# Four graph-convolution passes: source tables scaled when they are written, all scans in one direction, bias inside the product, layernorm's last step on VectorE

**Profile.** The page is one execution under the profiler, slowest core; times in us unless marked ns, Lnnn a source line. Parts: engine busy times, 40 slices in busy tenths (PEclk is TensorE's granted clock), DMA queues, the critical chain, the costliest instruction groups (busy, mean ns, idle before and its releaser), DMA issues. The chain is left out here.

```text
span 9400.2 us, 136648 instructions
## 1 busy us (share of the span) xinstructions
PE 7196.1 (77%) x25919; PEld 4159.1 (44%) x25919; DVE 6318.6 (67%) x17950; ACT 4521.3 (48%) x9416; POOL 5835.3 (62%) x6504
## 2 busy tenths in 40 slices
PE   4556557999989999999899999978877667753332
PEld 3445553444444444444566666643333334431111
DVE  5777772222244445666799999988888889975554
ACT  3666663444434444555444444447763347742222
POOL 5777777777744444444455555557766556657777
PEclk7666668999999999999776776769985779975555
DMA  3333434555545554555222222228865569963332
GB/s 82 96 96 101 102 97 123 145 147 147 145 142 151 152 153 139 152 153 153 72 59 61 59 61 59 62 71 216 212 174 136 135 168 253 253 174 102 101 102 81
DMA packets 1710442, 1195.09 MB, mean 127 GB/s; under 512 B 311023, under 2 KB 1535212, under 8 KB 1710316
## 3 DMA queue, kind: packets, MB, share of 16 engines
q1 hardware_dynamic: 1554780, 956.15, 35.7%
q0 software_dynamic: 150528, 236.27, 10.7%
q10 hardware_dynamic: 5008, 1.32, 0.1%
HBM read 737.93 MB, written 464.93 MB: 128 GB/s over the span
## 5 line engine op out<-in xcount | busy, mean ns | idle before, releaser
L1427 PE MATMUL bank<-ident,gcn_summed 128*128 128x128 f32 (+1 forms) x1568 | 329.6, 349 | 1102.9 <-DVE gcn_summed L1577 1102.8
L1051 POOL DMA_INDIRECT conv_src_rows<-t_h,conv_at_src x784 | 808.3, 1031 | 305.9 <-issue 190.0
L1394 POOL DMA_INDIRECT gcn_src_rows<-t_x,gcn_at_src x784 | 810.7, 1034 | 238.9 <-issue 191.5
L1527 ACT ACTIVATE gcn_y<-bank,gcn_b 64x512 f32<-64x512 f32 (+1 forms) x392 | 268.4, 685 | 1300.4 <-PE bank L1465 1300.4
L1427 PEld LDWEIGHTS bank<-ident,gcn_summed 128*128 128x128 f32 (+1 forms) x1568 | 204.9, 163 | 1424.4 <-issue 1172.7
L1188 ACT ACTIVATE conv_phi<-bank,phi_b 128x512 f32<-128x512 f32 x588 | 404.0, 687 | 654.7 <-PE bank L1126 654.7
L692 PE MATMUL bank<-wskip,node_x1T 128*128 128x128 f32 x784 | 303.8, 491 | 506.1 <-ACT node_x1T L722 506.1
L1244 DVE SCALAR_TENSOR_TENSOR conv_hT<-bank,proj_b,conv_convT 128x512 f32<-128x512 f32 x98 | 73.6, 751 | 846.3 <-ACT conv_convT L1202 846.3
L1125 PE MATMUL bank<-conv_srcT,w_src 128*128 128x512 f32 x1176 | 606.8, 598 | 5.2 <-ACT conv_srcT L1163 3.9
L1126 PE MATMUL bank<-conv_ownT,w_own 128*128 128x512 f32 x1176 | 603.9, 595 | 0.0
L1110 PE MATMUL bank<-conv_mean,psi_w 128*128 128x512 f32 x1176 | 555.1, 594 | 2.6 <-ACT conv_convT L1202 2.6
(11 more groups left out here) (317 smaller groups left out, 20379.5 us busy)
## 6 DMA issues: line engine op xcount, KB each, us to landing
conv_inv<-inv_count SPq DMA_DIRECT2D x294, 256.0 KB
t_h<-node_h_rows SPq DMA_DIRECT2D x196, 256.0 KB
t_x<-node_x_rows SPq DMA_DIRECT2D x196, 256.0 KB, 3.7
t_h<-conv_rows SPq DMA_DIRECT2D x196, 256.0 KB
gcn_own_rows<-t_x SPq DMA_DIRECT2D x196, 256.0 KB
gcn_n_rows<-t_x SPq DMA_DIRECT2D x196, 256.0 KB
gcn_res_rows<-t_x SPq DMA_DIRECT2D x196, 256.0 KB, 3.6
node_x_rows<-x SPq DMA_DIRECT2D x98, 256.0 KB
```

The lines of the kernel that those rows point to most:

```text
L1051: pool.indirect_dma_start(rows_[:, j * D:(j + 1) * D], None, table[:, :], bass.IndirectOffsetOnAxis(ap=index[:, j:j + 1], axis=0))\
L1394: pool.indirect_dma_start(src_rows[s][:, j * wide:(j + 1) * wide], None, table[:, :], bass.IndirectOffsetOnAxis(ap=at_src[u8][:, j:j + 1], ...
L1427: last = pe.transpose(b_agg[0:wide, j * P:(j + 1) * P], summed[s][:, j * wide:(j + 1) * wide], c.ident[:, :])
```

**Timings so far.**

| what | value |
|---|---|
| median time of 3 runs | 9407.92 us |
| profiled execution, its own time | 9401.96 us |
| its span | 9400.2 us |
| mean granted TensorE clock | 0.807 of full |
| busy: TensorE, VectorE, ScalarE, GpSimd | 7196.1, 6318.6, 4521.3, 5835.3 us |
| stretch of the four passes, by the 200 us windows | about 6230 to 9390 us |
| own-row scan of pass 1 (64x512), x97 | 1264 ns |
| placement product of pass 0 (128x256), x98 | 416 ns |
| ScalarE's scale and shift of layernorm (128x128), pass 0 and 2, x784 | 490 ns |

**Task.**

```python
# layer 2 (weighted edges, 128 -> 64, 64 -> 64), layer 3 (unweighted, 128 -> 128 twice)
deg  = segment_sum(w, dst)                      # w = edge_weight, 1 for self loops; layer 3: all 1
dinv = where(deg > 0, rsqrt(deg), 0)
norm = dinv[src] * w * dinv[dst]                # self loops are appended for all nodes below 50000
out  = segment_sum((h @ W)[src] * norm[:, None], dst) + b

x1 = relu(conv(x, W1, b1)); x2 = relu(conv(x1, W2, b2))
x  = layernorm(x + concatenate([x1, x2], 1))    # layer 2
h  = relu(conv(x, W1, b1)); h = relu(conv(h, W2, b2))
x  = layernorm(x + h)                           # layer 3
```

**Change tried.**

- Table rows are stored already multiplied by the node's `dinv` (`x2s`, `y1s`, `x3s`, `z1s`), by an extra ScalarE step at the end of the attention and of pass 1, by a GpSimd product in pass 0 and by VectorE's placement product in pass 2. The unscaled rows needed for the residual go to `x2`, `x3` and `u1` in runs of one partition.
- In a pass the own rows are added without scaling; the source rows are multiplied by the edge weight in the weighted passes only.
- All passes scan backward, so pass 1 no longer scans its own rows; `x1` comes from `u1`. 
- The bias is a second matmul (one row of bias times a row of root degrees) into the product's accumulator; relu then reads it without bias. The remaining `dinv` factor is applied with the residual (four operations of 128x128).
- Layernorm: root with eps as its bias on ScalarE, reciprocal straight into the scale where there is no mask, and the last step (times scale, plus shift) on VectorE instead of ScalarE.
- The lane's rows are moved with four consecutive rows per partition, and the order of steps and the lags change in all engines' loops; many buffers go from four slots to two.

```diff
-        sp.dma_start(tiles(n_rows[s][:, :]), group_rows(table, NODE0, g))   # "(j p) f -> p j f"
+        sp.dma_start(tiles(n_rows[s][:, :]), node_rows(table, NODE0, g))    # "(p j) f -> p j f"
...
 # VectorE
-        dve.tensor_tensor(by_tile(own_scaled[s], wide), by_tile(own_rows[u], wide),
-                          over_features(self_norm[:, cols], wide), ALU.mult)
-        dve.tensor_tensor(by_tile(src_scaled[s], wide), by_tile(src_rows[u], wide),
-                          over_features(norm[:, cols], wide), ALU.mult)
-        dve.tensor_tensor(summed[s][:, :], src_scaled[s][:, :], own_scaled[s][:, :], ALU.add)
+        from_ = src_rows[u]
+        if weighted:
+            dve.tensor_tensor(by_tile(src_scaled[s], wide), by_tile(src_rows[u], wide),
+                              over_features(columns(e.w2, g), wide), ALU.mult)
+            from_ = src_scaled[s]
+        dve.tensor_tensor(summed[s][:, :], from_[:, :], own_rows[u][:, :], ALU.add)
...
-        if n == 1:
-            dve.tensor_tensor_scan(y[s][0:wide, flow], mask[s][0:wide, flow], b_own[0:wide, flow], ...)
...
-        dve.tensor_tensor(res[s][:, :], b_rows[:, :], res_rows[s][:, :], ALU.add)
+        for j in range(TILES):
+            dve.scalar_tensor_tensor(res[s][:, of], from_[:, of], columns(sum_scale, g, j),
+                                     res_rows[s][:, of], ALU.mult, ALU.add)
...
+        for j in range(TILES):
+            dve.tensor_scalar(into[:, of], from_[:, of], ln[s].scale[:, j:j + 1],
+                              ln[s].shift[:, j:j + 1], ALU.mult, ALU.add)
...
 # ScalarE
-        layernorm_apply(act, into, from_, ln[s % 2])
+        if n == 0:
+            act.copy(plain[s4][:, :], b_rows[:, 0:TILES * HID2])
+        if n == 1:
+            act.copy(tiles(both[s4][:, :])[:, :, HID2:D], by_tile(b_rows, HID2))
+            for j in range(TILES):
+                act.activation(scaled_rows[s][:, of], rows[s][:, of], ACT.Identity, scale=columns(e.dinv3, g, j))
...
 # TensorE
-        pe.matmul(b_product[out_at:out_at + out_wide, :], c.gcn_w[n][:, :], agg[s][0:wide, :], start=True, stop=True)
+        pe.matmul(b_product[0:out_wide, :], c.gcn_w[n][:, :], agg[s][0:wide, :], start=True, stop=False)
+        pe.matmul(b_product[0:out_wide, :], bias_row, degree[m][0:1, :], start=False, stop=True)
...
 # GpSimd, pass 0
+        pool.tensor_tensor(by_tile(rows[s], HID2), by_tile(plain[s], HID2),
+                           over_features(columns(e.y1_scale, g), HID2), ALU.mult)
...
 # attention, ScalarE
+        for j in range(TILES):
+            act.activation(x2s_rows[s][:, of], x2_rows[s][:, of], ACT.Identity,
+                           scale=e.dinv2[:, bass.ds(at(g) * TILES + j, 1)])
```

More of the change, by code:

```diff
@@ L157, in build @@
         c.gcn_b = [sb(f"gcn_b{n}", [P, 1]) for n in range(4)]
+        c.l2_row, c.l3_row1, c.l3_row2 = (sb(n, [P, D]) for n in ("l2_row", "l3_row1", "l3_row2"))
+        c.eps = sb("eps", [P, 1])
         e = Named()
@@ L396, in _ @@
                     sp.dma_start(linear(row), inv[:, n, :]).then_inc(S["stored"], 16)
-                sp.wait_ge(S["stored"], 16 * 7)
+                for n, row in enumerate((r.rdeg2, r.rdeg3)):
+                    sp.dma_start(linear(row), rdeg[:, n, :]).then_inc(S["stored"], 16)
+                sp.wait_ge(S["stored"], 16 * 9)
                 sp.wait_ge(S["loaded"], 16 * 6)
@@ L908, in edge_scalars @@
         line = [sb(f"line{n}", [QUARTER, 4, P]) for n in range(2)]
-        own = [sb(f"own{n}", [P, COLS]) for n in range(2)]
-        weight, weighted_src = sb("weight", [P, COLS]), sb("weighted_src", [P, COLS])
+        weight, above, below, squared2, squared3 = (sb(n, [P, COLS]) for n in
+                                                    ("weight", "above", "below", "squared2", "squared3"))
         with nc.Block() as block:
@@ L942, in _ @@
                 dve.wait_ge(S["turned"], 1)
-                for n in range(2):
-                    last = dve.tensor_copy(own[n][:, :], bank[n][:, 0:COLS])
+                for n, own in enumerate((e.dinv2, e.dinv3)):
+                    last = dve.tensor_copy(own[:, :], bank[n][:, 0:COLS])
                 link(last)
[L946 to L950, removed]
+                dve.tensor_scalar(above[:, :], e.dinv2[:, :], 0.0, None, ALU.is_gt)
+                dve.tensor_tensor(squared2[:, :], e.dinv2[:, :], e.dinv2[:, :], ALU.mult)
+                link(dve.tensor_tensor(squared3[:, :], e.dinv3[:, :], e.dinv3[:, :], ALU.mult))
+                dve.tensor_tensor(e.w2[:, :], weight[:, :], above[:, :], ALU.mult)
+                dve.tensor_tensor(e.y1_scale[:, :], squared2[:, :], e.is_start[:, :], ALU.mult)
+                dve.tensor_tensor(e.z_scale[:, :], squared3[:, :], e.is_start[:, :], ALU.mult)
+                link(dve.tensor_scalar(below[:, :], above[:, :], -1.0, 1.0, ALU.mult, ALU.add))
+                dve.tensor_tensor(e.out2[:, :], e.dinv2[:, :], below[:, :], ALU.add)
 def columns_of(table, g):
@@ L1271, in _, with gcn_pass @@
                 run_steps(dve, step, 4, 12, 5)
-def gcn_pass(nc, c, e, r, bank, n, table, src_rows_at, backward, out_table, residual_table, node_table):
-    final = residual_table is not None
+def gcn_pass(nc, c, e, r, t, bank, n, table, out_table, out):
+    final = n % 2 == 1
     lane = not final
     weighted = n < 2
+    to_output = n == 3
     wide = HID2 if n == 1 else D
     out_wide = HID2 if weighted else D
[L1283 to L1290, removed]
-    def at(g):
-        return GROUPS - 1 - g if backward else g
-    with ExitStack() as ctx:
[L1296 to L1301, removed]
@@ new lines, in gcn_pass, with columns @@
+    flow = slice(None, None, -1)
+    entry = slice(0, 1)
+    norm_lag = 2
+    bias_row = (c.l2_row[0:1, 0:HID2], c.l2_row[0:1, HID2:D], c.l3_row1[0:1, :], c.l3_row2[0:1, :])[n]
+    root_degree = r.rdeg2 if weighted else r.rdeg3
+    sum_scale = e.out2 if weighted else e.dinv3
+    residual_table = t.x2 if weighted else t.x3
+    def at(g):
+        return GROUPS - 1 - g
+    def columns(tile_scalars, g, j=None):
+        if j is None:
+            return tile_scalars[:, bass.ds(at(g) * TILES, TILES)]
+        return tile_scalars[:, bass.ds(at(g) * TILES + j, 1)]
@@ new lines, in gcn_pass, with sb @@
+    with ExitStack() as ctx:
+        S = named_semaphores(nc, ctx, f"gcn{n}", "staged src_scaled summed turned agg product y y_turned plain_rows rows residual "
+                             "stats moments root inverse scale shift normed scaled_rows out_staged "
+                             "n_turned n_xT n_hid n_y1T n_hid2 n_y2 n_y1_turned n_y1_rows n_sum n_sum_turned n_sum_rows",
+                             four_slots="gathered own_in mask_in degree_in plain_in res_in n_in "
+                             "stored plain_out n_y1_out n_out res_out scattered")
+        def sb(name, shape, dt=F32, slots=4):
@@ L1307, in gcn_pass @@
+        mask = sb("mask", [P, GROUP], BF16)
+        degree = sb("degree", [1, GROUP])
         at_src = sb("at_src", [P, TILES], I32, 8)
-        agg = sb("agg", [P, GROUP])
-        y, rows = (sb(m, [P, GROUP], slots=4) for m in ("y", "rows"))
+        agg, y = (sb(m, [P, GROUP], slots=2) for m in ("agg", "y"))
+        rows = sb("rows", [P, TILES * (D if final else out_wide)])
         if final:
-            res_rows, res = (sb(m, [P, GROUP], slots=4) for m in ("res_rows", "res"))
+            both, res_rows, res, scaled_rows = (sb(m, [P, GROUP]) for m in ("both", "res_rows", "res", "scaled_rows"))
@@ L1312, in gcn_pass @@
             at_out = sb("at_out", [P, TILES], I32, 8)
         else:
[L1314 to L1317, removed]
+            n_rows, n_y1_rows, n_sum_rows, n_new = (sb(m, [P, GROUP]) for m in "n_rows n_y1_rows n_sum_rows n_new".split())
@@ L1324, in by_tile @@
+        lane_at2 = HID2 if weighted else 0
+        lane_y2 = n_y if lane and weighted else n_y2 if lane else None
         def by_tile(ap, width):
@@ new lines, in step @@
+                    if g is not None and lane:
+                        s = (u - 7) % 4
+                        if weighted:
+                            wait_alone(sp, S["passed"], S["plain_rows"], g + 1)
+                            sp.dma_start(partition_runs(t.u1, at(g)), plain[s][:, :]).then_inc(S["plain_out"][s], 16)
+                        wait_alone(sp, S["passed"], S["rows"], g + 1)
+                        sp.dma_start(group_rows(out_table, 0, at(g)), by_tile(rows[s], out_wide)).then_inc(S["stored"][s], 16)
@@ new lines, in step @@
+                    g = live(i, 8)
+                    if g is not None and lane:
+                        s = u
+                        wait_alone(sp, S["passed"], S["normed"], g + 1)
+                        into = node_rows(t.x3s, NODE0, g) if weighted else node_rows(out, 0, g)
+                        sp.dma_start(into, tiles(n_new[s][:, :])).then_inc(S["n_out"][s], 16)
+                    if g is not None and n == 1:
+                        s = u
```

(158 more changed lines are left out.)

325 lines of the change are left out of this document (126 added, 199 removed).

**Effect.** New time over old: 0.9981, so close to no change.

The changed kernel takes 9391.07 us, the median of 16 runs (9386.94 to 9396.86), against 9408.6 us before (16 runs, 9398.77 to 9416.9): a ratio of 0.9981 with a 95% interval of 0.9974 to 0.9989. It is faster, by less than a quarter of the 83 us forecast.

The account below looks back on a forecast made before the run. VectorE was taken as fullest in the first three passes, GpSimd as the last's bound; 0.5 us x 98 groups in pass 1 plus 0.35 x 98 in pass 2 made 83 us less: 9325 us, range 9220 to 9430.

Parts of the forecast that it names:

- Pass 1, counted as 0.5 us x 98 groups less: Second graph-convolution pass: VectorE's saving with its shorter latency was to give 0.5 us in each of 98 groups.
- VectorE's savings, 0.5, 0.4 and 0.8 us a group in passes 0, 1 and 2: First three graph-convolution passes: VectorE's net saving a group after removed scalings, scan and placement product, less added small operations.
- 1.0 us per four small operations: VectorE in the graph-convolution passes: four operations on 128x128 pieces were estimated at 0.8 to 1.2 us.
- Pass 0, nothing counted: First graph-convolution pass: no gain, since the bias matmul takes TensorE from 5.6 to 6.7 us a group, its present period.
- Pass 2, 0.35 x 98 = 34 us: Third graph-convolution pass: 0.35 us gained in each of 98 groups, with TensorE going from 5.1 to 6.2 us a group.
- Pass 3, nothing counted: Last graph-convolution pass: no gain, as GpSimd's four gathers and four scatters a group bind it, busy 160 us of 200.
- Attention, nothing counted: Attention stage before the passes: the extra ScalarE work there was counted as no change.
- The strongest way to a slower kernel: TensorE and GpSimd limit pass 0 at 7.5 us a group, pass 2 gains nothing, pass 3's gathers slow: about 9470 us; slower 0.18.
- A rival reason: Set for the follow-up runs: VectorE still sets the periods, so omitting the bias saves under 30 us; no chance given.

**Why the prediction was wrong.**

The forecast was 9325 us (9220 to 9430), 83 us faster; the kernel takes 9391 us, 17.5 us faster than before. The direction and the range hold, the size does not.

The main cause of the small gain is the bias, moved from ScalarE's relu, where it took 0.09 us a group, into a second f32 matmul of 512 columns. With that matmul alone left out the changed kernel took 9300.2 us: it costs 91 us, five times what the change brought. The forecast had allowed for it in passes 0 and 2. The step that failed is pass 1: the bias was priced at nothing there and cost 43 us, and VectorE's saving, which should have shortened the pass by 49 us, was worth 8.5.

- *Pass 1, counted as 0.5 us x 98 groups less: wrong, and the largest miss.* Forecast was 49 us less, measured 35 more. The bias was priced for passes 0 and 2 and left out of this one. TensorE's granted clock in a window of pass 1 was 0.61 in the kernel before and is 0.50 after. At that level the bias matmul takes 1.96 us a group (the product itself went from 1.49 to 1.96), and it lies in a loop in which TensorE's product, relu and the next turn follow one another. Leaving the bias out took 43 us off this pass. The clock stayed at 0.50 without it; what the pass would take at a higher clock was not run. The rest of the miss is VectorE: the forecast counted 0.4 us a group saved there, the trace gives about 0.1, because the eight 128x128 operations cost 2.26 us a group, near the upper end of the 1.6 to 2.4 that was estimated, against a removed scan, half a product and a sum. Without the bias the pass is 8.5 us shorter than before.
- *VectorE's savings, 0.5, 0.4 and 0.8 us a group in passes 0, 1 and 2: too large, and not the sum of what the forecast lists.* With its own 1.0 us per four small operations, the listed terms give 0.1, -0.4 and 0.3. The residual sum of pass 1 and some operations on four columns go as well, but it does not name them. Measured were -0.2, 0.1 and 0.4.
- *Pass 0, nothing counted: nearly right, partly by luck.* It lost 7.5 us. TensorE went from 165 to 194 us of 200, as forecast. But VectorE also got about 0.2 us a group more, not 0.5 less: its sum of source and own rows takes 1165 ns instead of 692 on average, and the sums that overlap GpSimd's new product take 1.13 to 1.32 us while the others stay at 0.69. No run took that product away. From the first scan to the last the pass lost 17 us, and its run-out, which the forecast did not count, gave 9 back. Without the bias the pass is only 18 us shorter, with VectorE busy 183 of 200.
- *Pass 2, 0.35 x 98 = 34 us: right, and for the reason given.* 44 us were measured: 33 from the first scan to the last, which is 0.34 us a group, and 11 in the run-out, which was not forecast. VectorE's saving was 0.4 us a group where 0.8 was forecast; TensorE's 6.2 us a group, which the forecast took as the limit, is what it is busy now (197 of 200 us at 6.3 us a group). Without the bias the pass would be 30 us shorter still.
- *Pass 3, nothing counted: wrong, to the good.* It is 26 us shorter, though GpSimd's four gathers and four scatters a group are the same. They are quicker, 968 and 998 ns instead of 998 and 1032, because VectorE makes one operation with two operands in SBUF a group instead of three, and a gather or scatter that starts inside one takes longer. Two such products put back in this pass alone lengthened it by 49 us, with VectorE still idle a third of the time.
- *Attention, nothing counted: right within 4 us.* The 13.8 us that the kernel is later at the attention's start were not forecast and stay unexplained.
- *The strongest way to a slower kernel* named a first pass at 7.5 us a group. It stayed at about 6.8; the pass that did slow down was the one not named.
- A rival reason was that VectorE, having taken the layernorm's last step, is the main brake. It falls by the 91 us of the bias alone, but VectorE is the next limit: with the bias left out it is busy 172 to 185 us of 200 in the first three passes. With the step back on ScalarE at the head of its loop the kernel took 9658 us, so the move itself was sound with this order of steps; how other places on ScalarE would do was not tried. Nor were the scaled tables, the lags and the buffers tried one by one.

**What to carry to other kernels.**

Price a term that moves between engines at the clock and in the loop of each stage that it enters, not only in the stages where the target engine is already full. An addend that cost 0.09 us inside an activation cost 1.1 to 2.0 us here as a matmul with one row over 512 columns. Replacing one wide operation by four narrow ones saved little here: compare busy time a group, not the list of what is removed.

**What the runs showed of the hardware.**

- A matmul that sums over one row takes as long as one over 128: 616 ns a half against 600 ns in pass 0.
- An indirect DMA of GpSimd that starts while VectorE is inside an operation with two operands in SBUF takes longer by about what is left of that operation. In the last pass of the kernel before, scatters that begin 0.05 to 0.10 us into a 128x512 product or sum take 1.46 to 1.51 us, gathers that begin 0.20 to 0.25 us into one 1.26 to 1.29, and scatters outside one, or 0.50 us or more into one, 0.98 to 1.04. The 34 scatters that begin less than 0.045 us into one take 1.00 us as well. The other way round hardly any loss shows: a gather that began at 8703.91 us, just ahead of a product at 8703.92, took 0.98 us, and the 71 own-row products there that begin during an indirect DMA take 0.67 us, as the others do. The Trainium skill, in "SBUF — State Buffer", section "SBUF: two separate sides", calls the shared ports an exclusive lock that goes to whichever starts first, for VectorE's operations with two inputs in SBUF against GpSimd operations that read SBUF; these traces agree where VectorE starts first, with half a microsecond as the most that they show, and show next to no delay of VectorE where an indirect DMA started first.
- GpSimd's product with two operands in SBUF (128x256) slows VectorE's sum: in pass 0 of the kernel after the sums that overlap it take 1.13 to 1.32 us, the others 0.69.
- A relu of 64x512 on ScalarE takes 682 ns with a bias and 591 ns without, in the same pass.
- The scale-and-shift of 128x128 f32 with one tensor operand is no quicker than the multiply-add with two: 63.1 and 63.3 us for 224 of each in the same stretch of pass 1.
